# Edge list stored once and gathered at any edge, 36 slots a table row instead of 48

### What does this kernel compute?

```python
xn = _layernorm(x)
w = alpha[rel, 0]                       # rel: the type of each edge, 0..10
support = xn @ weight
out = segment_sum(w[:, None] * support[col], row, N)         # row = src, col = dst
out = out + segment_sum(w[:, None] * support[row], col, N)
x = x + (out + bias) + _L0_mix_ref(xn, Wqkv, Wout, gamma)    # attention
x = x + _L0_ffn_ref(_layernorm(x), ...)                      # experts
```

### What was edited?

The list is stored once as `NG * GE` rows of one slot (key and weight) instead of four copies, each shifted by 12 slots, in rows of 48. The list gather starts at the node's first edge itself, so the arithmetic that picks copy and row goes, and no slots are lost to the start. `SLOTS` falls from 48 to 36 and `HALO`, the reach of the test that counts edges of one node, from 40 to 36. A table row is then 256 + 72 floats (1312 B) instead of 256 + 96 (1408 B), and the passes over the lists in `weigh` are a quarter shorter.

```diff
-    SLOTS, SHIFT = 48, 12
-    COPIES = SLOTS // SHIFT
-    HALO = 40
+    SLOTS = HALO = 36
     GC = NG + 1
     ROW = D + 2 * SLOTS
...
-    LROWS = -(-(NG * GE + SLOTS) // SLOTS)
...
-    assert PADS >= SLOTS + SHIFT and COPIES == 4 and 1 << 4 == 2 * LEFT
+    assert PADS >= SLOTS and 1 << 4 == 2 * LEFT
...
-        list_dram = nc.dram_tensor("list_dram", (COPIES * LROWS, 2 * SLOTS), F32).ap()
+        list_dram = nc.dram_tensor("list_dram", (NG * GE, 2), F32).ap()
...
-            sp.wait_ge(s_const, 2)
-            for j in range(COPIES):
-                rest = 2 * (LROWS * SLOTS - NG * GE + j * SHIFT)
-                sp.dma_start(bass.AP(tensor=list_dram.tensor, offset=2 * (j + 1) * LROWS * SLOTS - rest,
-                                     ap=[[rest, 1], [1, rest]]), iota_c[0:1, 0:rest]).then_inc(e_st, 16)
             sp.wait_ge(e_w, 2)
             sp.wait_ge(e_lkey, 1)
-            for j in range(COPIES):
-                for p0, p1 in ((0, 112), (112, NG)):
-                    at_ = (j * LROWS * SLOTS - j * SHIFT + p0 * GE) * 2
-                    if p0 == 0 and j:
-                        skip = j * SHIFT
-                        sp.dma_start(bass.AP(tensor=list_dram.tensor, offset=at_ + 2 * skip,
-                                             ap=[[2 * GE, 1], [1, 2 * (GE - skip)]]),
-                                     list_s[0:1, skip:GE]).then_inc(e_st, 16)
-                        p0, p1, at_ = 1, 113, at_ + 2 * GE
-                    elif j:
-                        p0, at_ = 113, at_ + 2 * GE
-                    sp.dma_start(bass.AP(tensor=list_dram.tensor, offset=at_, ap=[[2 * GE, p1 - p0], [1, 2 * GE]]),
-                                 list_s[p0:p1]).then_inc(e_st, 16)
+            for p0, p1 in ((0, 112), (112, NG)):
+                sp.dma_start(bass.AP(tensor=list_dram.tensor, offset=2 * GE * p0, ap=[[2 * GE, p1 - p0], [1, 2 * GE]]),
+                             list_s[p0:p1]).then_inc(e_st, 16)
...
             pool.wait_ge(i_index, 1)
-            pool.wait_ge(e_st, 16 * (4 * COPIES - 1))
+            pool.wait_ge(e_st, 32)
             for b in range(NB):
                 quart = sum(b >= q for q in QUARTS[1:])
                 pool.indirect_dma_start(lists[:, b], None, list_dram[:, :],
...
             dve.wait_ge(i_start, 1)
-            do(V.tensor_scalar(start_f, bank[2][:, 0:NB], 0.0, float(NG * GE - SLOTS - SHIFT), ALU.max, ALU.min))
-            do(V.tensor_scalar(twelfth, start_f, 1.0 / SHIFT, -0.5 + 0.5 / SHIFT, ALU.mult, ALU.add))
-            do(V.scalar_tensor_tensor(fix_f, twelfth, -float(SHIFT), start_f, ALU.mult, ALU.add))
-            do(V.scalar_tensor_tensor(twelfth, fix_f, float(SHIFT) - 0.5, twelfth, ALU.is_gt, ALU.add))
-            t.mark(V.tensor_scalar(copy_i, twelfth, COPIES - 1, None, ALU.bitwise_and))
-            do(V.tensor_scalar(twelfth, twelfth, 2, None, ALU.logical_shift_right))
-            V.scalar_tensor_tensor(index, copy_i, float(LROWS), twelfth, ALU.mult, ALU.add).then_inc(i_index, 1)
+            V.tensor_scalar(index, bank[2][:, 0:NB], 0.0, float(NG * GE - SLOTS), ALU.max, ALU.min).then_inc(i_index, 1)
```

More of the change, by code:

```diff
@@ L345, in program @@
         spot = low2[:, SA * NB:SA * NB + SA * P].rearrange("p (s a c r) -> p s a c r", s=SEGS, a=3, c=8)
[L346 to L349, removed]
         index = small(NB).bitcast(I32)
```

### What does the profiler show before the change?

How to read it: one execution, slowest core, us unless ns; L and a number is a source line. 1 busy time by engine, 2 the same in 40 slices (tenths; PEclk the granted TensorE clock), 3 DMA queues, 4 the chain that set the end, 5 groups by cost and what they waited for, 6 DMA issues and landing times.

```text
span 1301.1 us, 17109 instructions
## 1 busy us (share of the span) xinstructions
PE 999.1 (77%) x5052; PEld 659.1 (51%) x5052; DVE 908.2 (70%) x2732; ACT 399.6 (31%) x1543; POOL 900.9 (69%) x900
## 2 busy tenths in 40 slices
PE   6047977864577988788888988887977788778777
PEld 3034455642355655555555655555655465455454
DVE  7464587369777787877777788777777786687721
ACT  6553261121223322333233322333231333222211
POOL 5475777667777777777777777777777777777200
PEclk9559998987788898899898988899978898888877
DMA  7876566665666666666666666666666666665310
GB/s 167 222 213 192 148 191 193 185 197 150 177 175 171 179 178 173 182 183 191 181 180 182 179 178 174 185 184 189 178 176 176 180 172 182 182 185 167 90 39 18
DMA packets 128227, 222.54 MB, mean 171 GB/s; under 512 B 26058, under 2 KB 86371, under 8 KB 128132
## 3 DMA queue, kind: packets, MB, share of 16 engines
q0 software_dynamic: 54752, 152.23, 42.0%
q1 hardware_dynamic: 73236, 69.18, 18.7%
q10 hardware_dynamic: 144, 0.01, 0.0%
HBM read 188.52 MB, written 32.82 MB: 170 GB/s over the span
## 4 chain that ended last, share of the span: by engine, by line
POOL 33%; PE 19%; DVE 16%; issue 15%; DMA 12%; ACT 3%; SPq 2%; DVEq 0%; ACTq 0%
POOL gath L650 33%; PE bank L1503 4%; PE bank L1482 3%; DMA gath<-table,cols 3%; DMA xn_in<-table 3%; DVE found L1105 2%; DMA agg_dram<-s_out 2%; PE bank L1455 2%; DMA base_dram<-region 2%; PE bank L1420 2%; DVE hot L1117 1%; DMA region<-base_dram 1%; DVE hot L1119 1%; DMA region<-in_x_dram 1%; PE bank L1631 1%
## 5 line engine op out<-in xcount | busy, mean ns | idle before, releaser
L650 POOL DMA_INDIRECT gath<-table,cols x831 | 836.5, 1007 | 269.7 <-issue 244.7
L1503 PE MATMUL bank<-gath,hot 128*64 128x256 f32 x1898 | 291.9, 459 | 167.2 <-DVE hot L1119 167.0
L1503 PEld LDWEIGHTS bank<-gath,hot 128*64 128x64 f32 x1898 | 149.7, 162 | 285.2 <-DVE hot L1119 194.1
L791 ACT ACTIVATE region<-bank,head 125x32 f32<-125x32 f32 x400 | 110.3, 345 | 4.7 <-DVE head L1201 4.7
L1103 DVE TENSOR_TENSOR match<-gath,rkey 128x336 f32<-128x336 f32 (+1 forms) x119 | 59.9, 504 | 67.3 <-DMA gath<-table,cols 65.7
L1105 DVE TENSOR_REDUCE found<-match 128x14 f32<-128x686 f32 (+1 forms) x119 | 103.1, 867 | 4.1
L791 ACT ACTIVATION_READ_ACCUMULATOR region<-bank,head 125x1 f32 x400 | 99.2, 266 | 0.0
L1631 PE MATMUL bank<-region 128*128 128x250 f32 x400 | 97.9, 389 | 0.0
L844 ACT ACTIVATE region<-bank,sb_s 128x250 f32<-128x250 f32 x24 | 11.3, 470 | 263.6 <-PE bank L1671 247.3
L1119 DVE TENSOR_TENSOR hot<-hot,wall 128x512 f32<-128x512 f32 (+1 forms) x120 | 83.3, 694 | 4.1
L1117 DVE TENSOR_TENSOR hot<-iota_w,rel 128x512 f32<-128x512 f32 (+1 forms) x120 | 82.9, 691 | 4.1
(11 more groups left out here) (255 smaller groups left out, 1713.1 us busy)
## 6 DMA issues: line engine op xcount, KB each, us to landing
gath<-table,cols POOLq DMA_INDIRECT x831
agg_dram<-s_out SPq DMA_DIRECT2D x119, 64.0 KB
xn_in<-table SPq DMA_DIRECT2D x25, 250.0 KB
region<-in_x_dram SPq DMA_DIRECT2D x25, 250.0 KB
region<-agg_dram SPq DMA_DIRECT2D x25, 250.0 KB
base_dram<-region SPq DMA_DIRECT2D x25, 250.0 KB
region<-base_dram SPq DMA_DIRECT2D x25, 250.0 KB
out_dram<-region SPq DMA_DIRECT2D x25, 250.0 KB
```

The source lines that it names most:

```text
L650: pool.indirect_dma_start(gath[:, BT * par + i], None, table[0:N, :], bass.IndirectOffsetOnAxis(ap=cols[:, b, i:i + 1], axis=0)).then_inc( ...
L791: last = act.activation(q_e[0:U, s, h * DH:(h + 1) * DH], bank[6][0:U, s * D + h * DH:s * D + (h + 1) * DH], ACT.Exp, bias=head[0:U, 0, i: ...
L1503: last = M(bank[par][WINDOW * h:WINDOW * h + WINDOW, 0:D], hot[:, k % 4, i], gath[:, slot, 0:D], start=(s == (1 if b == h == 0 else 0)), s ...
```

### How fast was the old version?

| | |
|---|---|
| time, median of 3 runs | 1303.41 us (1300.93 to 1305.61) |
| profiled execution, its own time | 1302.81 us |
| span of the profiled execution | 1301.1 us |
| granted TensorE clock, mean | 0.875 |
| TensorE matmul (PE) busy | 999.1 us (77%) |
| VectorE (DVE) busy | 908.2 us (70%) |
| GpSimd (POOL) busy | 900.9 us (69%) |
| ScalarE (ACT) busy | 399.6 us (31%) |
| DMA | 222.54 MB, mean 171 GB/s |

### What happened to the run time?

The changed kernel takes 22,699.9 us, the median of six runs (22,691.25 to 22,708.58), against 1306.59 us for the kernel before in the same runs: 17.41 times as long, 95% interval 17.36 to 17.45.

What follows compares the result with a forecast made beforehand. GpSimd's issue of 831 row gathers, 1.30 us each, was taken to set the end, with a chain in the front before it. Savings of 9 + 2 + 0.5 = 11.5 us gave 1292 us, range 1286 to 1299.

Steps and rivals of the forecast that it cites:

- six small operations: VectorE operations for the list index, before the list gathers: they go, hidden behind the one copy's landing; no gain counted.
- that landing: The one remaining copy of the list, issued near 31 us, has landed at about 37; list gathers cannot start before.
- strongest way to the other side: List or table gathers split or read more slowly; 0.1 us more per table gather gives 1375 us; slower had chance 0.06.
- The front: Before the table gathers: 2.58 MB less to store, 10.9 us at 236 GB/s, so GpSimd gains 9 us.
- The main phase: The 831 row gathers: no gain per gather from shorter rows, 2 us back from GpSimd's stalls on TensorE's sums.
- the tail: The end of the kernel: 0.5 us gained.
- three passes of VectorE over the lists: In the table-gather stretch: they shrink by a quarter, some 0.45 us a half body on VectorE.
- waits for TensorE's sums: GpSimd's stalls during the row gathers: only 17.4 us in all, of which 2 us were counted back.

### Why was the prediction wrong by a factor of 17?

The change stored the list of all edges' keys and weights once instead of in four shifted copies, gathered each node's list from its first edge, and cut a table row from 48 slots to 36. The forecast was 1292 us; the kernel took 22,700 us.

**The main cause: the kernel ran its second, slow way to make the graph sum, because one node's list began one edge late.** The kernel has a test at the end of its main phase that counts the partners found, and a block of 1680 serial passes that runs if the count is off. An entry that is exactly 0 (edge 0, dst 0, position 0) passes the test `>= 0` as the end of a node, and adds 1 to the start of node 29, whose first edge is 460. The kernel before had this fault too. It did no harm there: the start was rounded down to a multiple of 12, and 460 and 461 both give 456, with 48 slots to reach over the extra edges in front. The new index is the start itself, 461; edge 460 is not in node 29's list, one partner is not found, and the flag is set. With `>=` turned into `>` in the changed kernel, and nothing else, it took 1285.74 us. With the late start kept and the test made to let a sum of squares of 1 through, it took 1281.47 us (a single run), so the count was off by exactly one. With the flag forced on in the kernel before, that kernel took 22,871.76 us (a single run). The three together show cause, size and place.

**The step that failed** was that the six small operations which made the index were taken for time only: they "go, hidden behind that landing". That is right as a cost (the index was ready at 33.3 us, and GpSimd waited for the list until 45.9 us), but they were also what made the kernel tolerant of a start that is off by one. The prediction never asked what the old arithmetic did to a wrong value. Nor did it name the conditional block among the ways to a slower kernel: the block stands in the source as `flagged`, its test counts what the changed lists deliver, and the sum put it at nothing. What it costs is 21.4 ms. The strongest way to the other side that it did name, gathers at 8 B addresses or rows of 1312 B being read more slowly, is not what happened: with those addresses and rows kept, the kernel without the second way is faster than before.

**The front came out as forecast, within a wide interval.** GpSimd was said to gain 9 us, as three of the four copies of the list no longer have to land. With the front changed alone (one copy, any start, 48 slots as before, the comparison strict), table gathers started at 104.6 us instead of 115.8 and the time fell by 9.0 us as a difference of medians (ratio 0.9942, 0.9910 to 0.9975, which is 3 to 12 us). The wait for the list fell from 22.4 us to 13.0 in the changed kernel, and that of VectorE for x from 17.0 to 7.6. Both waits, of GpSimd and of VectorE, shrank by 9.4 us when 2.58 MB were taken away, where the bytes at 236 GB/s were said to be worth 10.9. SyncE also had nine stores of keys and weights fewer to issue, and came to the loads of x behind them at 31.3 us instead of 40.6; whether the bytes or the issues set this time is not shown. The Trainium skill, "DMA: Bandwidth & Descriptors", section "Issuing engines are not separate DMA queues", says that DMAs started by different engines run on the same 16 DMA engines and interleave. The trace before is in line with that, with a DMA share of 1.01 between 40 and 60 us, when SyncE's transfers and, from 45.9 us, GpSimd's list gathers were in flight.

**The main phase was mis-sized.** It was given 2.5 us with the tail; without the second way, going from 48 slots to 36 was worth 1298.48 - 1285.74 = 12.7 us, as the difference of two medians. Part of the reasoning was also off. The three passes of VectorE over the lists fell from 504 + 512 + 867 = 1883 ns to 422 + 427 + 692 = 1541 ns, 0.34 us for each half body of seven tiles where 0.45 was said. A second saving was not in the sum at all: the shorter reach of the test (`HALO` 36 instead of 40) takes four of 39 passes over the sorted edges from VectorE, 4.3 us of busy time. Neither saving goes to the end directly: VectorE waits longer for the gathers, by more than it saves. Before the change:

```profile
L1105 DVE TENSOR_REDUCE found<-match 128x14 f32<-128x686 f32 (+1 forms) x119 | 103.1, 867 | 4.1
...
L1104 DVE TENSOR_TENSOR match<-match,gath 128x336 f32<-128x336 f32 (+1 forms) x119 | 60.9, 512 | 4.1
L1103 DVE TENSOR_TENSOR match<-gath,rkey 128x336 f32<-128x336 f32 (+1 forms) x119 | 59.9, 504 | 67.3 <-DMA gath<-table,cols 65.7 <-DVE region L1238 0.3
...
L1083 DVE SCALAR_TENSOR_TENSOR mcheck<-keys 119x896 bf16<-119x896 f32 x39 | 42.4, 1087 | 0.6
```

In the changed kernel with the strict comparison, without the second way:

```profile
L628 POOL DMA_INDIRECT gath<-table,cols x831 | 837.0, 1007 | 260.0 <-issue 246.5 <-PE bank L1475 7.9 <-DMA table<-gath 5.7
...
L1077 DVE TENSOR_REDUCE found<-match 128x14 f32<-128x518 f32 (+1 forms) x119 | 82.4, 692 | 4.1
...
L1076 DVE TENSOR_TENSOR match<-match,gath 128x252 f32<-128x252 f32 (+1 forms) x119 | 50.9, 427 | 4.1
L1075 DVE TENSOR_TENSOR match<-gath,rkey 128x252 f32<-128x252 f32 (+1 forms) x119 | 50.2, 422 | 125.1 <-DMA gath<-table,cols 124.5
...
L1055 DVE SCALAR_TENSOR_TENSOR mcheck<-keys 119x896 bf16<-119x896 f32 x35 | 38.1, 1088 | 0.6
```

VectorE's wait for the rows was 65.7 us and is 124.5, so GpSimd sets the pace more clearly than before, at the same 1007 ns an instruction: a gather takes as long without the 96 B that its rows lost, as the prediction said. What GpSimd gained in this trace is 9.5 us fewer waits for TensorE's sums (17.4 to 7.9). But with 36-slot passes, the shorter reach and rows of the old width those waits were 17.0 us, and the time was still 8.3 us below that with 48 slots. So which part of the 12.7 us comes from the passes, which from the reach, which from the rows, and by which wait, is not shown; the forecast of 2 us here had counted only GpSimd's waits for TensorE's sums.

With the comparison made strict, and so without the second way, the change makes the kernel 1.7% faster (0.9835, 0.9767 to 0.9902), about 22 us where 11.5 were forecast. So even without the second way the size was off, by the main phase.

### What carries over to other kernels?

A kernel with a test of its own and a slow way behind it has two times. Before a change to it is costed, ask whether the change moves the test: look for conditional blocks in the source and for lines of it that the profile does not show at all. Arithmetic that rounds, clamps or pads may cost almost nothing (here six operations of about 0.2 us, off the critical path) and still be what makes a wrong value harmless; before it is removed, work the boundary values through (position 0, node 0, an entry of exactly 0). After such a jump, read the instruction count and the new groups first: 125,193 instead of 17,109 instructions said before any experiment that work had been added, and the 831 table gathers still took 946 ns each at the median, so slower gathers were not the cause.

### What did the runs show of the hardware?

- An indirect gather of 128 rows takes 0.94 us of GpSimd whether a row has 288 B (median 944 ns), 384 B (944 ns), 1312 B (946 ns) or 1408 B (946 ns), with about 0.3 us between two. List rows of 384 B landed in 5.3 us at the median, both from multiples of 384 B (the kernel before) and from any 8 B address (one copy of the list, 48 slots), and rows of 288 B from 8 B addresses in 4.9 us, so starts at any 8 B cost nothing that these traces show.
- An indirect accumulating store of 128 rows of 1 KB takes 1.58 us of GpSimd and lands in 3.8 us at the median (a gather in the same passes: 0.99 and 3.0 us). In a chain in which each pass waits for its store, a pass takes 12.03 us. The kernel waits because passes may add to the same row; the Trainium skill, "DMA: Bandwidth & Descriptors", section "Rules for kernel authors", says that an accumulating DMA reads its destination and writes it later, and that a write which lands in between is lost, so one has to wait for the earlier DMA's semaphore. No run here took that wait away.
